# The first query tile's eight score steps placed among the ffn, norms and products of groups 2 and 3

## The edit

It reorders the lists of all five engines, so that all eight steps of the first query tile, 48 maxima tiles, four batches of maxima and the first `back` (the turn of a finished pair of units) stand ahead of the steady loop, which begins at step 8 in place of 4. To free banks for this, products from group 2 on use bank 5 alone (`kq_bank`), transposes from the second of group 2's third norm on bank 0 alone (`tr_bank`), and the ffn of groups 2 and 3 bank 1 alone (`tok_bank`). Steps 2 to 7 write their probabilities alternately into slots 2 and 3, as slots 0 and 1 share their place with `xT2`, the ffn's input (`slot`). The causal mask of the maxima is added by VectorE for every query tile (`added_by_vector`); before, TensorE added it for query tile 1. The batches of maxima of later query tiles and the DMAs of the parts are ordered anew. The load of the exponential's table is written first in ScalarE's list, with square roots behind it. The diff, cut in the lists of single calls and where only a bank or slot is renamed:

```diff
--- before.py
+++ after.py
@@ -56,15 +56,15 @@
 KQ_ITEMS = 5
 
 
-STREAM = [(2, 0), (2, 1), (2, 2), (3, 0), (2, 3), (3, 1), (3, 2), (3, 3)]
+STREAM = [(2, 0), (2, 1), (3, 0), (2, 2), (3, 1), (2, 3), (3, 2), (3, 3)]
 LN_ORDER = [(1, g) for g in range(GROUPS)] + STREAM
 LN = {e: i for i, e in enumerate(LN_ORDER)}
 FIRST_PARTS = [(0, 1), (1, 2)] + [(t, t + 2) for t in range(2, TILES, 2)]
-SCALE_ORDER = [(2, 0), (3, 0), (2, 1), (3, 1), (2, 2), (3, 2), (2, 3), (3, 3)]
+SCALE_ORDER = [(2, 0), (3, 0), (2, 1), (2, 2), (3, 1), (2, 3), (3, 2), (3, 3)]
 SCALE = {e: i for i, e in enumerate(SCALE_ORDER)}
-TURN_ORDER = [(1, g) for g in range(GROUPS)] + [(2, 0), (2, 1), (2, 2), (3, 0), (2, 3), (3, 1), (3, 2), (3, 3)]
+TURN_ORDER = [(1, g) for g in range(GROUPS)] + [(2, 0), (2, 1), (3, 0), (3, 1), (2, 2), (2, 3), (3, 2), (3, 3)]
 TR = {e: 2 * i for i, e in enumerate(TURN_ORDER)}
-TOK_ORDER = [('x', 0), ('x', 1), ('x', 2), ('f', 0), ('x', 3), ('f', 1), ('f', 2), ('f', 3)]
+TOK_ORDER = [('x', 0), ('x', 1), ('f', 0), ('x', 2), ('f', 1), ('x', 3), ('f', 2), ('f', 3)]
 TOK = {e: 2 * i for i, e in enumerate(TOK_ORDER)}
 
 
@@ -94,13 +94,13 @@
 MAX_R = max(count for _, _, count in ROWS) * GT
 ROW_KINDS = sorted({count * GT for _, _, count in ROWS})
 BATCH_OF = {(j, u): b for b, (j, first, count) in enumerate(ROWS) for u in range(first, first + count)}
-AHEAD = 4
-WEIGHED = 4
-ONE_BUFFER = 4
-ROWS_AHEAD = 2
-TILES_AHEAD = 31
-BACKS_AHEAD = 0
-MAX_LEAD = [0] * ROWS_AHEAD + [3, 8, 8, 6, 6, 8, 8, 8]
+AHEAD = 8
+WEIGHED = 6
+ONE_BUFFER = 8
+ROWS_AHEAD = 4
+TILES_AHEAD = 48
+BACKS_AHEAD = 1
+MAX_LEAD = [0] * ROWS_AHEAD + [8, 6, 6, 8, 8, 8]
 MAXIMA_END = [FIRST_OF[j, first] - lead for (j, first, _), lead in zip(ROWS, MAX_LEAD)]
 
 
@@ -137,7 +137,7 @@
 def added_by_vector(tile):
 
     _, u, j, a, c = tile
-    return c == j and (j >= 2 or j == 0)
+    return c == j and (True)
 
 
 def batch_of(tile):
@@ -173,7 +173,7 @@
 
 
 TILES_FIRST, BESIDE = maxima_plan()
-AHEAD_ITEMS = TILES_FIRST[0:10] + [('rows', 0)] + TILES_FIRST[10:22] + [('rows', 1)] + TILES_FIRST[22:31]
+AHEAD_ITEMS = TILES_FIRST[0:10] + [('rows', 0)] + TILES_FIRST[10:16] + [('rows', 1)] + TILES_FIRST[16:37] + [('rows', 2)] + TILES_FIRST[37:48] + [('back', 0)] + [('rows', 3)]
 MAX_ORDER = AHEAD_ITEMS + [t for tiles in BESIDE for t in tiles] + [("back", len(BLOCKS) - 1)]
 BESIDE_FROM = len(AHEAD_ITEMS)
 MAX_INDEX = {t: m for m, t in enumerate(MAX_ORDER)}
@@ -281,7 +281,19 @@
 
     def kq_bank(i):
 
-        return KB + 1 if i % 2 else KB if i < KQ_ITEMS * (GROUPS - 1) else TP
+        return KB + 1 if i % 2 or i >= KQ_ITEMS * 2 else KB
+
+    def tr_bank(i):
+
+        return TP + i % 2 if i < TR[3, 2] else TP
+
+    def tok_bank(i):
+
+        return TB + i % 2 if i < TOK["f", 2] else TP + 1
+
+    def slot(s):
+
+        return 2 + s % 2 if s < ONE_BUFFER else s % SLOTS_P
 
     def score_bank(s):
 
...
@@ -576,6 +588,8 @@
             if g >= 1:
                 act.wait_ge(swap_ok, g)
                 act.wait_ge(cos_ok, 2 * g)
+            if g == 0:
+                act.wait_ge(tok_ok, TOK["x", GROUPS - 1] + 2)
             i = KQ_ITEMS * g + c
             act.wait_ge(kq_ok, i + 1)
             act.activation(kf[:, c, 0:GTOK], ps[:, kq_bank(i), :], ACT.Identity, bias=biases[:, 1, c:c + 1]).then_inc(kq_used, 1)
@@ -673,96 +687,99 @@
         def exponentials(s):
             off = step_offset(s)
             act.wait_ge(sc_ok, s + 1)
-            if s >= SLOTS_P:
+            if 2 <= s < ONE_BUFFER:
+                act.wait_ge(pv_ok, s - 1)
+            elif s >= SLOTS_P:
                 act.wait_ge(pv_ok, s - SLOTS_P + 1)
+            if s == ONE_BUFFER:
+                act.wait_ge(tok_ok, 2 * len(TOK_ORDER))
             bank = score_bank(s)
-            act.activation(prob[:, s % SLOTS_P, :, :, off:].rearrange("p k h t -> p (k h) t"),
+            act.activation(prob[:, slot(s), :, :, off:].rearrange("p k h t -> p (k h) t"),
                            ps[:, bank:bank + 2, :].rearrange("p b (h t) -> p (b h) t", t=OG)[:, :, off:],
                            ACT.Exp, scale=HD ** -0.5).then_inc(p_ok, 1)
 
         def exp_table():
             act.activation(sd[:, CLOSE, 1:2], eps[:, :], ACT.Exp).then_inc(table_ok, 1)
-            act.wait_ge(tok_ok, 2 * len(TOK_ORDER))
 
         act.wait_ge(ones_in, 16)
+        exp_table()
+        deviation(LN[2, 0])
         turned_second(0, 0)
-        deviation(LN[2, 0])
         turned_second(0, 1)
         turned_second(1, 0)
         turned_second(1, 1)
         deviation(LN[2, 1])
...
-        queries(2)
+        exponentials(0)
         third_norm(3, (0, 1))
         third_norm(3, (2, 3))
-        middle(1)
-        exp_table()
+        exponentials(1)
         turned_third(3, 0)
+        values(2, (1,))
+        high(2)
+        exponentials(2)
         turned_third(3, 1)
-        values(2, (0,))
-        values(2, (1,))
+        exponentials(3)
         keys(3, 0)
+        exponentials(4)
+        middle(2)
+        weighted(0)
         keys(3, 1)
-        high(2)
-        exponentials(0)
-        queries(3)
-        exponentials(1)
-        exponentials(2)
-        middle(2)
-        values(3, (0,))
-        exponentials(3)
-        values(3, (1,))
-        exponentials(4)
         exponentials(5)
         exponentials(6)
+        queries(3)
         exponentials(7)
-        weighted(0)
+        values(3, (0,))
+        values(3, (1,))
+        exponentials(8)
+        exponentials(9)
...
@@ -957,6 +974,8 @@
 
                 n = item[1]
                 j, v = BLOCKS[n]
+                if n == 0:
+                    dve.wait_ge(tr_ok, TR[3, GROUPS - 1] + 2)
                 back = bank[:, 0:PAIR * OG].rearrange("p (t h e) -> p t h e", h=HG, e=COLS)
                 dve.reciprocal(rec[:, n, :, :], back[:, :, :, HD]).then_inc(rec_ok, 1)
                 dve.wait_ge(rec_ok, n + 1)
@@ -1049,66 +1068,76 @@
...
         sines(1)
+        tiles(AHEAD_ITEMS[0:2])
         rotated(1)
+        tiles(AHEAD_ITEMS[2:7])
         after_ffn(3, 0)
+        tiles(AHEAD_ITEMS[7:8])
+        batch_maxima(0)
+        third_statistics(3, 0)
+        tiles(AHEAD_ITEMS[8:10])
         after_ffn(3, 1)
-        third_statistics(3, 0)
+        tiles(AHEAD_ITEMS[10:13])
         third_statistics(3, 1)
+        tiles(AHEAD_ITEMS[13:15])
         third_variance(3)
+        swapped(2)
+        tiles(AHEAD_ITEMS[15:16])
         third_scale(3)
+        tiles(AHEAD_ITEMS[16:17])
+        batch_maxima(1)
         third_shift(3)
-        tiles(AHEAD_ITEMS[0:4])
-        swapped(2)
-        tiles(AHEAD_ITEMS[4:9])
-        batch_maxima(0)
-        tiles(AHEAD_ITEMS[9:22])
-        batch_maxima(1)
+        tiles(AHEAD_ITEMS[17:36])
+        batch_maxima(2)
+        tiles(AHEAD_ITEMS[36:45])
         swapped(3)
-        tiles(AHEAD_ITEMS[22:33])
+        tiles(AHEAD_ITEMS[45:51])
+        batch_maxima(3)
+        tiles(AHEAD_ITEMS[51:53])
         for s in range(AHEAD, len(STEPS)):
             if s in MAXIMA_END[ROWS_AHEAD:]:
                 batch_maxima(MAXIMA_END.index(s, ROWS_AHEAD))
@@ -1165,6 +1194,13 @@
 
         def tok_wait(i):
 
+            if i == TOK["f", 2]:
+                pe.wait_ge(tr_sb[1], TR[3, 2] // 2)
+                return
+            if i > TOK["f", 2]:
+                kind, g = TOK_ORDER[(i - 1) // 2]
+                pe.wait_ge(x2_ok, GT * g + 2 * ((i - 1) % 2) + 2)
+                return
             kind, g = TOK_ORDER[(i - 2) // 2]
             if kind == "x":
                 pe.wait_ge(x1_ok, 2 * g + i % 2 + 1)
...
@@ -1201,8 +1237,11 @@
 
         def turn_third(g, c):
             i = TR[3, g] + c
-            pe.wait_ge(tr_sb[i % 2], i // 2)
-            to = ps[:, TP + i % 2, :].rearrange("p (n j) -> p j n", j=GT)
+            if i > TR[3, 2]:
+                pe.wait_ge(tr_sb[(i - 1) % 2], (i - 1) // 2 + 1)
+            else:
+                pe.wait_ge(tr_sb[i % 2], i // 2)
+            to = ps[:, tr_bank(i), :].rearrange("p (n j) -> p j n", j=GT)
             for j in range(GT):
                 if c == 0:
                     pe.wait_ge(xn3_ok, GT * g + j + 1)
@@ -1217,9 +1256,7 @@
                 if i == 0:
                     pe.wait_ge(layer_in, LAYER)
                 if i >= 2:
-                    pe.wait_ge(kq_used, i - 1)
-                if i == KQ_ITEMS * (GROUPS - 1) + 1:
-                    pe.wait_ge(tr_sb[0], TR[3, g] // 2 + 1)
+                    pe.wait_ge(kq_used, i - 1 if i < KQ_ITEMS * 2 else i)
             if n == 0:
                 pe.wait_ge(tr_sb[half], TR[3, g] // 2 + 1)
             if n < 2:
@@ -1312,7 +1349,8 @@
             if s < AHEAD:
                 first_of_unit(s)
             if s == 0:
-                pe.wait_ge(x2_ok, TILES)
+                pe.wait_ge(x1_ok, 2 * GROUPS)
+                pe.wait_ge(x2_ok, GT * 2)
                 pe.wait_ge(ones_in, 16)
                 pe.wait_ge(hide_ok, 3)
             if s == ONE_BUFFER:
@@ -1335,14 +1373,16 @@
             n, u, k = STEPS[s]
```

(216 more changed lines are left out.)

19 lines of the change are left out of this document (7 added, 12 removed).

## What the kernel has to compute

```python
x = x + linear_attention(layernorm(x))     # 16 heads of 64, no softmax: q (k^T v) / 8, then W_o
x = x + ffn(layernorm(x))                  # x W^T + pooled(x) disha; one 256x256 matrix in effect
x = x + causal_attention(layernorm(x))     # 16 heads of 16, rope, biases, softmax over earlier tokens
x = x + ffn(layernorm(x))                  # the same ffn
```

## Baseline

| what | us |
|---|---|
| median of 3 runs | 245.8 (245.34 to 246.15) |
| the profiled execution, its own time | 246.23 |
| its span on the slowest core (3); all cores | 244.4; 243.0 to 244.4 |
| TensorE busy (PE) | 234.4 (96%) |
| TensorE weight loads (PEld, overlapping PE) | 170.9 (70%) |
| VectorE busy (DVE) | 171.9 (70%) |
| ScalarE busy (ACT) | 135.0 (55%) |
| GpSimd busy (POOL) | 72.7 (30%) |
| chain that ended last | PE 76%, DVE 14%, ACT 3%, DMA 3%, issue 2%, POOL 1% |

### Profiler output for the unedited kernel

The page is one execution under the profiler, slowest core; times in us unless marked ns, Lnnn a source line. Parts: engine busy times, 40 slices in busy tenths (PEclk is TensorE's granted clock), DMA queues, the critical chain, the costliest instruction groups (busy, mean ns, idle before and its releaser), DMA issues.

```text
span 244.4 us, 8224 instructions; the slowest of 8 cores (243.0 to 244.4 us)
## 1 busy us (share of the span) xinstructions
PE 234.4 (96%) x3345; PEld 170.9 (70%) x3345; DVE 171.9 (70%) x470; ACT 135.0 (55%) x205; POOL 72.7 (30%) x92
## 2 busy tenths in 40 slices
PE   7999999999999999999988999999999999999984
PEld 2898488888778684637655566787777777787852
DVE  3873231777827896868689999889898988734424
ACT  3792130022874496925625567686766677755652
POOL 4000030000015268975974236222116202111100
PEclk9999999999999999999999999999999999999999
DMA  5999991000000517720380064322000000000002
GB/s 101 296 320 271 290 323 62 21 0 3 1 0 0 150 53 197 196 54 0 76 245 13 6 165 111 80 50 43 3 3 3 6 4 3 3 3 3 3 1 89
DMA packets 20247, 19.86 MB, mean 81 GB/s; under 512 B 8178, under 2 KB 18290, under 8 KB 20082
## 3 DMA queue, kind: packets, MB, share of 16 engines
q1 hardware_dynamic: 20210, 19.33, 28.8%
HBM read 10.24 MB, written 0.52 MB: 44 GB/s over the span
## 4 chain that ended last, share of the span: by engine, by line
PE 76%; DVE 14%; ACT 3%; DMA 3%; issue 2%; POOL 1%; SPq 0%; ACTq 0%; DVEq 0%
PE ps L1162 14%; PE ps L1328 14%; PE ps L1251 12%; PE ps L1361 11%; DVE pm L946 6%; PE ps L1375 5%; PE ps L1226 3%; PE ps L1146 3%; PE ps L1423 3%; PE ps L1389 3%; POOL hml L492 1%; DMA x<-in_x 1%; DMA region_k<-hml 1%; PE ps L1267 1%; DVE ps L943 1%
## 5 line engine op out<-in xcount | busy, mean ns | idle before, releaser
L679 ACT ACTIVATE region_p<-ps 128x1024 f32<-128x1024 f32 x80 | 71.1, 936 | 43.8 <-PE ps L1328 34.3
L946 DVE TENSOR_REDUCE pm<-ps 128x1 f32<-128x512 f32 x112 | 69.3, 655 | 9.6 <-PE ps L1251 7.0
L1251 PE MATMUL ps<-region_k,qst 96*32 96x512 bf16 (+3 forms) x640 | 47.8, 353 | 2.5 <-DVE pm L946 1.3
L500 POOL TENSOR_TENSOR region_p<-region_p,seen 128x128 int32<-128x128 int32 x48 | 20.9, 457 | 68.3 <-ACT region_p L679 68.3
L1328 PEld LDWEIGHTS ps<-qst,region_k 98*128 98x128 bf16 x640 | 35.5, 98 | 8.2 <-issue 5.1
L1328 PE MATMUL ps<-qst,region_k 98*128 98x128 bf16 (+3 forms) x640 | 40.3, 212 | 0.0
L1361 PE MATMUL ps<-region_p,vu 128*17 128x128 f32 (+3 forms) x1280 | 37.7, 258 | 0.5 <-DVE region_t L985 0.5
L1361 PEld LDWEIGHTS ps<-region_p,vu 128*17 128x17 f32 x1280 | 30.8, 97 | 7.8 <-ACT region_p L679 1.3
L1251 PEld LDWEIGHTS ps<-region_k,qst 96*32 96x32 bf16 x640 | 14.1, 94 | 19.1 <-DVE pm L943 6.1
L943 DVE CUSTOM_DVE_ANT_0 ps<-ps,masks 128x128 f32<-128x128 f32 (+3 forms) x48 | 23.4, 498 | 3.9 <-PE ps L1251 3.6
L463 POOL TENSOR_TENSOR region_p<-region_p,region_r 128x1024 f32<-128x1024 f32 x4 | 9.4, 2362 | 38.7 <-ACT region_p L590 38.7
(11 more groups left out here) (145 smaller groups left out, 310.3 us busy)
## 6 DMA issues: line engine op xcount, KB each, us to landing
region_k<-hml SPq DMA_DIRECT2D x24, 256.0 KB, 3.1
region_r<-in_rope SPq DMA_DIRECT2D x1, 2048.0 KB, 15.3
x<-in_x SPq DMA_DIRECT2D x7, 256.0 KB, 6.3
qst<-hml SPq DMA_DIRECT2D x24, 64.0 KB, 2.9
region_k<-in_wvT_a SPq DMA_DIRECT2D x1, 1024.0 KB, 11.2
region_k<-in_wkT_a SPq DMA_DIRECT2D x1, 1024.0 KB, 13.2
region_k<-in_woT_a SPq DMA_DIRECT2D x1, 1024.0 KB, 17.2
region_k<-in_wq_a SPq DMA_DIRECT2D x4, 256.0 KB, 12.1
```

Source lines behind the costliest of these rows:

```text
L500: last = pool.tensor_tensor(tile, tile, seen[:, :].unsqueeze(1).to_broadcast([P, HG, OT]), ALU.mult)
L679: act.activation(prob[:, s % SLOTS_P, :, :, off:].rearrange("p k h t -> p (k h) t"), ps[:, bank:bank + 2, :].rearrange("p b (h t) -> p (b ...
L946: dve.tensor_reduce(to, bank[:, 0:keys], AX.X, ALU.max).then_inc(mx_done, 1)
L1251: last = pe.matmul(ps[h * COLS:(h + 1) * COLS, bank, 0:keys], qst[0:KROWS, j, head_of(u, h), a * OT:(a + 1) * OT], kst[0:KROWS, head_of(u, ...
```

## Forecast, written ahead of the run

TensorE was taken to bound the kernel nearly everywhere, except 120 to 150 us, where VectorE is saturated. The terms, -4 - 1.6 + 2.5 = about -3 us, took 245.8 us to 242.9 us, range 239.5 to 247.8.

## On the chip

Change in run time: +3.2%.

The changed kernel took 253.0 us (median of 5, 252.3 to 255.7) against 245.8 us: 7.2 us slower, a ratio of 1.032 (95% interval 1.026 to 1.038). The ratios here are formed from the single runs; the two medians alone give 1.029. The forecast was 242.9 us in a range of 239.5 to 247.8.

The account below looks back on a forecast made before the run.

Parts of the forecast that it names:

- VectorE's saturated stretch gives 4 us back: 120 to 150 us: with maxima, scores and a weighing done before the steady loop, 4 of 2.3 to 6 us return.
- hidden 6 us: 120 to 150 us: weight loads of 5.82, 5.72 and 6.28 us against 7.6, taken as throughput, lose about 6 us.
- The mask on VectorE gives TensorE 1.6 us: Query tile 1's diagonal: 16 tiles save TensorE about 0.1 us each, 1.6 us together; VectorE pays 2.8 us in slack.
- The single bank costs 2.5 us: Ten products of groups 2 and 3 wait for eviction and releases, about 1.2 us, mostly covered; 0.25 us charged each.
- The strongest way to slower: Groups 0 and 1's third norms, two 1.5 us stalls; held-back evictions, 0.6 us a product: 249 us; slower 0.32.

## Afterwards

### Why the prediction was wrong

**The main cause.** The kernel became 7.2 us slower (253.0 against 245.8 us). The largest part that a run isolates is the load of the exponential's table at the head of ScalarE's list. With the load alone put back to just before the first exponential the kernel took 249.95 us, 3.1 us less by the medians (4.1 us by the ratios, 1.016 against 1.032, with about 2 us of doubt). ScalarE's two loads (1.28 us each, exponential and then square root again) and their activations stood for 3.0 us ahead of the transposed copies that the first ffn reads, TensorE stood still 2.64 us, and on five of eight cores its granted clock then fell (0.61 from 50 to 54 us on the slowest core; the ffn's 16 matmuls took 5.08 us instead of 3.69). The prediction put this at nothing without a reason, though the move stood in the diff and the 1.28 us of such a load in the trace of before. The Trainium skill's page "ScalarE: Activation LUTs", section "What ACT_TABLE_LOAD costs", gives 1283 ns for the load, which this trace shows, and 1380 ns of drain, 2.66 us for each switch. Two switches by that figure would be an estimated 5.3 us; here two loads with their two small activations took 3.0 us in all. The drain isn't seen: ScalarE had been idle for 10 us before the first load, and the second began 0.02 us after an activation had ended.

**The place of the loads was not enough.** The same two loads at the head of the kernel before made it only 0.3% slower (246.55 against 245.85 us), with a gap of 0.56 us. There 3.62 us of linear attention lay between the transposes and the ffn and covered the copies; the gap came from VectorE, whose addition for the ffn's bank stood behind a reciprocal that waited 1.98 us for the late square root. The change had halved that cover, to 1.89 us. So this part of the loss is an interaction: a longer way through ScalarE and less TensorE work to hide it.

**"VectorE's saturated stretch gives 4 us back": failed.** The prediction took VectorE at 9.9 of 10 us, with TensorE short of work from 120 to 150 us, as a loss that earlier maxima would cure. In the profile after, VectorE is 88 to 94% busy from 130 to 160 us, and TensorE idle 1.7 us there against 2.3 us before. The shortage moved with the work instead of going away. On a core at full clock in both profiles TensorE was idle 2.47 us from 110 to 160 us before and 1.81 us after (1.56 us with the load put back): 0.7 to 0.9 us came back, not 4. The products and norms into which the work was put paid more than that: from 50 to 110 us the same core was idle 0.62 us before and 2.78 us with the load put back. The estimate of a hidden 6 us, from the share of weight loads, found nothing to stand on either: 18.2 us of weight loads in those 30 us after, 17.8 before.

**"The mask on VectorE gives TensorE 1.6 us": failed.** With the mask of the 16 tiles given back to TensorE, in a variant of the changed kernel, the time was 253.28 against 253.27 us, with about 1.1 us of doubt. Nor was TensorE rid of 1.6 us: on the same full-clock core it counted 64 matmuls fewer after and 0.6 us less busy time (233.4 against 234.0 us). The rows gave 3.7 us of busy time for these 64 matmuls before; 0.1 us a tile stood in none of them. That TensorE and VectorE pace each other there, so that work moved from one to the other wins nothing, fits this, but no run shows it.

**"The single bank costs 2.5 us": right in kind, too dear.** The prediction charged 0.25 us for each of ten products. Two banks for group 2's five took off 0.8 us in one variant and 0.3%, 0.7 us, in another, the second within its noise. The gaps that vanished, 0.47 and 0.28 us, add up to that. Group 3's share wasn't tried, and neither were the single banks of the transposes and of the ffn.

**The strongest way to slower** was said to be stalls behind the third norms and product evictions held up by eight exponentials, with 249 us. The direction was the one that came, and "ScalarE's in-order queue" was the right suspect by name, but what held it up were table loads, at the second norm's copies, and the clock behind a stall was not counted at all. Chances of 0.58 for faster rested on a gain that no row had shown to be recoverable.

**What is left.** Of the 4.1 us that remain once the load is put back, 2.8 us are on cores whose clock never fell (245.9 against 243.1 us). The rest goes with the clock: after a wait of 0.92 to 1.8 us near 90 us, for the last of twelve DMAs of the keys' and queries' parts that SyncE issued one by one, it was lower on two of eight cores in the profiled run (0.83 from 90 to 100 us), and cores with such a clock took 248.1 us. Of the 2.8 us, the bank's two gaps are 0.75 us, and the wait at 90 us is 0.6 to 1.4 us more than the 0.35 us that the kernel before waits at its first tiles; the last 0.6 to 1.4 us are spread over the reordered middle and were isolated by no run, so their cause stays open. A later place for the first maxima tiles on TensorE alone made things worse, 253.3 us, because VectorE's list still had two tiles ahead of the rotation on which the keys hang; with VectorE's list turned round as well the kernel was back at a ratio of 1.017 (249.9 us set against the 245.8 of before), no better than with nothing but the table load moved (1.016). So the wait near 90 us is shown, and its clock with it, but a repair that wins it back was not found.

### What to carry to other kernels

Price every table load at its new place: look up what waits behind it in ScalarE's list and how much TensorE work, in us, lies between the producer and the consumer; here the same two loads cost 0.7 us under 3.62 us of cover and 3.1 us under 1.89 us. Look too for a second way to the same consumer, as here through VectorE. When lists of several engines are reordered together, trace each moved item through all of them, since one item left ahead of another in a single list (here one rotation behind two tiles) was worth 1.5%. Before counting a saturated stretch as a gain, look at the stretch that takes the work: here the first gave back 0.7 to 0.9 us of idle time and the second took 2.0 to 2.2.

### What the runs showed of the hardware

- A stall of 2.6 us of TensorE was followed by a lower granted clock on 5 of 8 cores and not on the other 3, in one execution of one program. After one of 1.03 us in the same place no core fell in the profiled execution. After waits of 0.92 to 1.8 us near 90 us 2 of 8 fell, and two cores with waits as long as theirs (1.7 and 1.8 us) did not. A fall cost 1.4 us at once (5.08 against 3.69 us for the same matmuls) and about 2 us of span (250.5 against 248.6 us after; 248.1 against 245.9 us with the load put back). The kernel before had such a clock on 6 of 216 core spans, the kernel after on 26 of 40. As the metric is the slowest core, one core is enough for the whole kernel to take longer.
- SyncE took 0.60 to 0.65 us to issue each of eleven DMAs of a row of twelve, and 1.02 us for the other: the last began 7.6 us after the first, against a flight of 3.2 us.
- Two loads of ScalarE's tables with a small activation behind each took 3.0 us; the second load began 0.02 us after the activation before it.
